# Audio tower on eight cores: where TensorE's dummy matmuls stand, the order in both norms, and one wait of VectorE

## The chip, the cores and the metric

The kernel runs on all 8 cores of one Trainium2 chip, in two dies of four cores (0 to 3, 4 to 7). Each core computes four of the 32 sequences; nothing passes between cores. The metric is the device time in microseconds of the slowest core.

## The reference

```python
y = relu(einsum('btk,ok->bto', windows_of_5(x), W) + b)        # x: 32 x 500 x 64, y: 32 x 496 x 128
y = (y - mean(y, (0, 1))) * rsqrt(var(y, (0, 1)) + eps) * gamma + beta
h = y + attention(layernorm(y))
h = h + lstm(layernorm(h))

# attention: q, k, v = gelu(x Wq + bq), ...; 8 heads of 16, 496 positions
o = softmax(q k' / 4) v
return gelu(o Wo + bo)

# lstm, per step t: four sets of gate weights; the set is chosen by an argmax
logits = [h, c, x_t] @ W_sel.T + b_sel
g = (x_t @ W_ih[s].T + h @ W_hh[s].T + b_ih[s] + b_hh[s])  for s = argmax(logits)
i, f, g, o = split(g)
c = sigmoid(f) * c + sigmoid(i) * tanh(g)
h = sigmoid(o) * tanh(c)
```

## The kernel before, in words

The program is written out by hand for the five engines, in five blocks. Between two blocks stands a barrier: no engine begins the next block before all have ended the last. Inside a block each engine has its list of instructions in program order, and semaphores tie them together.

*Conv* (TensorE: PE). All 32 sequences on every core, since the batch norm takes its mean over all of them. ScalarE applies the relu, VectorE gathers statistics. PE ends with CONV_FILL = 12 dummy matmuls: 128 x 512 of zeros (`busy`) into a bank that nobody reads.

*First norm and projections.* For each of the core's four sequences n: `centred(n)` multiplies by a centring matrix, ScalarE squares, `variance(n)` takes the mean over channels in four matmuls with one column each, ScalarE takes the square root (std), VectorE the reciprocal, `spread(n)` turns the result into a row for all 128 partitions (bank `wide`), ScalarE copies it to SBUF (`take_rstd`), VectorE multiplies (`normed`). Then q, k and v are projected (`project`), ScalarE takes the Gelu, VectorE and GpSimd split q and k into bfloat16 parts, and `turn_v` transposes v through one bank, which VectorE empties (`copy_v`). Sync stacks the parts of q and k by DMA, 12 loads for a sequence, as soon as they are ready. NORM_FILL = 6 dummies stand at the start of PE's list. The Gelu table is loaded by hand behind the last std.

*Attention.* For each sequence there are 8 half steps h (a piece c of 124 queries and a half j of the heads), each with four k: 128 steps of the same kind. `scores` (one matmul, 96 x 496) gives the scores of a head, of which VectorE takes the row maximum; GpSimd splits the four maxima into three parts, `max_rows` brings them into rows of the stacked q, ScalarE copies them; `scores_t` (four matmuls) gives the same scores transposed and less the maximum, ScalarE takes the exponential, `times_v` (four matmuls, two k later) multiplies by v and sums. `turn` and `turn_back` transpose the result and, scaled, back. `seq` weaves these together: scores run two half steps ahead. At the start stand ATTN_FILL = 24 dummies in a row (line 654), then the eight `scores` of the first two half steps, then `max_rows(0, 0)`. The scores have two banks, so that each but the first two waits for the row maximum of the last but one.

*Second norm.* `wo` (the output projection), Gelu, the sum into Y, a table load for Sqrt, and then the same as in the first norm, into the recurrence's input `xz`. Its `keep_clock(n)` issues n dummies: two behind `wo`, one behind each `centred`, four behind the last `variance`, one behind each `spread`, four at the end.

*Recurrence.* 496 steps; the first 7 stand written out, then a loop of 8 steps runs. In step t PE multiplies h by the state weights of all four sets (`state_part`), ahead of them c's logits (`c_logits`). ScalarE takes from the logits by how much a set is behind, and the tanh of the gates; VectorE makes the selection `sel`, the products `vv` (forget) and `uu` (input), and their sum `c2`. PE picks the chosen set and turns the rows (`turn`, `turn_o`), and brings c of all sets into rows for the next step (`c_rows`, from `c2`). ScalarE takes tanh of c (`tc`) and copies c (`cs`), VectorE writes the new h into a ring of 8 slots (`hs`, line 1181), which the next step's matmuls wait for. Every four steps GpSimd adds h and Y for the output (`add_out`). Before h is written over a slot of the ring, the addition that read it must be done: in steps t = 8, 12, ..., 492 VectorE waits for `s_add`, right ahead of its wait for the tanh (lines 1179 and 1180). PE's list starts with ENTRY_FILL = 16 dummies, behind waits for the weights and for `place`, a matrix that VectorE first copies in this block; ScalarE's list starts with the load of the Tanh table.

## Time and profile before

| | us |
|---|---|
| three runs | 1458.95, 1474.15, 1491.43 |
| median | 1474.15 |
| the profiled execution, its own time | 1471.01 |
| its span, slowest core (5) | 1469.2 |
| spans of the eight cores | 1444.6 to 1469.2 |
| granted TensorE clock, mean over the span | 0.964 (core 5) to 0.982 (core 3) |
| PE busy | 1415.3 (96%) |
| DVE busy, ACT busy, POOL busy | 630.4, 709.2, 115.2 |

The span goes from a core's first instruction to its last; what lies around it is 1.8 us. PE is TensorE's matmul side, PEld its weight loads, DVE VectorE, ACT ScalarE, POOL GpSimd, SP Sync. Matmuls are pipelined, and their ends are modelled: a busy PE is not one at its peak. The granted clock is a share of 2.4 GHz.

On core 5 the conv goes on to 82 us, the first norm to 118, attention from 118 to 304, the second norm to 322, the recurrence to the end.

### The profile page before, as it was taken

The numbers are of one execution on the slowest core, as the hardware profiler recorded it, in microseconds if no ns is written. First come the engines' busy times: TensorE is split into PE (matmuls) and PEld (weight loads), VectorE is DVE, ScalarE is ACT, GpSimd is POOL, SyncE is SP. The second block draws the span as 40 slices with busy tenths as digits, with TensorE's granted clock in tenths as the row PEclk, the third lists the DMA queues.
The fourth block names the chain that finished last, engine by engine and source line by source line (L and its number), as shares of the span: only waits on it lengthen the run. The fifth ranks groups of instructions, "written<-read, shape, count | busy, mean of one in ns | idle before, by whom it ended". The sixth has DMA issues, their size and how long they took to land.

```text
span 1469.2 us, 105609 instructions; the slowest of 8 cores (1444.6 to 1469.2 us)
## 1 busy us (share of the span) xinstructions
PE 1415.3 (96%) x48394; PEld 1065.3 (73%) x48394; DVE 630.4 (43%) x2784; ACT 709.2 (48%) x3749; POOL 115.2 (8%) x467
## 2 busy tenths in 40 slices
PE   7997999988999999999999999999999999999999
PEld 3344666656777777777777777777777777777777
DVE  1255447723444444444444444444444444444443
ACT  2252447754444444444444444444444444444444
POOL 3011111200000000000000000000000000000000
PEclk9996559999999999999999999999999999999999
DMA  9225033000000000000000000000000000000000
GB/s 216 92 27 58 1 43 44 2 2 5 0 2 0 2 0 2 0 2 0 2 0 2 0 2 0 2 0 2 0 2 0 2 0 2 1 1 2 0 2 2
DMA packets 13273, 19.39 MB, mean 13 GB/s; under 512 B 2284, under 2 KB 10620, under 8 KB 12924
## 3 DMA queue, kind: packets, MB, share of 16 engines
q1 hardware_dynamic: 13180, 18.38, 7.0%
q8 instruction: 30, 0.49, 0.1%
q14 instruction: 63, 0.52, 0.1%
HBM read 11.27 MB, written 1.02 MB: 8 GB/s over the span
## 4 chain that ended last, share of the span: by engine, by line
PE 73%; issue 3%; ACT 2%; DVE 0%; POOL 0%; POOLq 0%; DVEq 0%
PE g_ig L1014 15%; PE g_lf L1032 14%; PE g_lf L1014 12%; PE g_lf L1027 8%; PE g_o L1021 7%; PE cr L1042 7%; PE g_ig L979 4%; PE g_lf L979 2%; PE g_o L986 2%; PE g_o L1037 2%; ACT tc L1145 2%; ACT cs L1147 1%; PE g_ig L972 0%; PE g_o L972 0%; PE g_lf L972 0%
## 5 line engine op out<-in xcount | busy, mean ns | idle before, releaser
L1014 PE MATMUL g_ig<-wh,hs 128*16 128x128 f32 (+3 forms) x7920 | 309.2, 273 | 1.0 <-issue 1.0
L1162 DVE TENSOR_SCALAR sel<-kc,behind 128x8 f32<-128x8 f32 x495 | 114.1, 231 | 424.5 <-ACT over L1134 424.5
L1134 ACT ACTIVATE over<-g_lf 128x4 f32<-128x4 f32 x495 | 86.3, 174 | 349.0 <-PE g_lf L1014 349.0
L1014 PE MATMUL g_lf<-wh,hs 128*16 128x68 f32 (+3 forms) x7920 | 215.6, 226 | 0.9 <-DVE hs L1181 0.5
L1021 PE MATMUL g_o<-wh,hs 128*16 128x128 f32 (+3 forms) x3960 | 200.0, 273 | 0.7 <-issue 0.7
L1014 PEld LDWEIGHTS g_ig<-wh,hs 128*16 128x16 f32 (+3 forms) x7920 | 197.8, 100 | 1.8 <-issue 1.6
L1145 ACT ACTIVATE tc<-g_lf 128x4 f32<-128x4 f32 x496 | 85.8, 173 | 203.1 <-PE g_lf L1032 203.0
L1138 ACT ACTIVATE tig<-g_ig 128x128 f32<-128x128 f32 x496 | 137.9, 278 | 35.6 <-PE fill L1063 4.3
L1042 PE MATMUL cr<-c,sel 128*24 128x64 f32 (+3 forms) x3960 | 153.1, 226 | 1.0 <-issue 1.0
L1181 DVE SCALAR_TENSOR_TENSOR hs<-g_o,tc 128x4 f32<-128x4 f32 x496 | 80.4, 162 | 167.5 <-ACT tc L1145 165.0
L1027 PEld LDWEIGHTS g_lf<-wc,cs 128*16 128x16 f32 (+3 forms) x3960 | 68.0, 97 | 103.7 <-ACT cs L1147 103.6
L1032 PEld LDWEIGHTS g_lf<-sel,vv 128*32 128x32 f32 x3960 | 92.8, 107 | 67.0 <-DVE sel L1162 28.5
L1142 ACT ACTIVATE to<-g_o 128x128 f32<-128x128 f32 x496 | 137.7, 278 | 1.0 <-PE g_o L1021 1.0
L1172 DVE SCALAR_TENSOR_TENSOR uu<-tig 128x64 f32<-128x64 f32 x496 | 112.0, 226 | 55.5 <-ACT tig L1138 7.8
L1014 PEld LDWEIGHTS g_lf<-wh,hs 128*16 128x16 f32 (+3 forms) x7920 | 126.9, 99 | 10.9 <-DVE hs L1181 0.7
L1027 PE MATMUL g_lf<-wc,cs 128*16 128x4 f32 (+3 forms) x3960 | 114.0, 175 | 19.2 <-ACT cs L1147 0.3
L1032 PE MATMUL g_lf<-sel,vv 128*32 128x4 f32 x3960 | 121.8, 179 | 1.4 <-DVE vv L1167 1.0
L1032 PE MATMUL g_lf<-sel,uu 128*32 128x4 f32 x3960 | 121.8, 183 | 1.3 <-issue 0.8
L1176 DVE TENSOR_TENSOR c<-uu,vv 128x64 f32<-128x64 f32 x495 | 111.2, 225 | 17.0
L724 DVE TENSOR_REDUCE nm<-s 124x1 f32<-124x496 f32 x128 | 85.7, 674 | 74.8 <-PE s L580 74.1
L1021 PEld LDWEIGHTS g_o<-wh,hs 128*16 128x16 f32 (+3 forms) x3960 | 114.1, 100 | 1.1 <-issue 0.9
L1037 PE MATMUL g_o<-sel,to 128*32 128x4 f32 x3960 | 111.5, 173 | 1.1 <-issue 1.0
(161 smaller groups left out, 1982.3 us busy)
## 6 DMA issues: line engine op xcount, KB each, us to landing
X<-x_dram SPq DMA_DIRECT2D x31, 250.0 KB, 12.0
q_stack<-parts SPq DMA_DIRECT2D x24, 124.0 KB, 4.7
k_stack<-parts SPq DMA_DIRECT2D x24, 124.0 KB, 6.8
wx<-w_ih_dram SPq DMA_DIRECT2D x1, 1040.0 KB
wh<-w_hh_dram SPq DMA_DIRECT2D x1, 1040.0 KB
out_dram<-ob SPq DMA_DIRECT2D x15, 64.0 KB, 1.6
kc<-consts_dram SPq DMA_DIRECT2D x1, 282.0 KB, 19.2
aw<-attn_w_dram SPq DMA_DIRECT2D x1, 256.0 KB, 19.0
```

Of the source, the lines that this page charges most:

```text
L1014: made.append(nc.tensor.matmul(bank[32 * s:32 * s + m, 0:n], hs[:, at:at + m], wh[:, s, half, cols], start=False, stop=True, skip_group_ch ...
L1021: last = nc.tensor.matmul(bank[32 * s:32 * s + m, 0:C], hs[:, at:at + m], wh[:, s, :, O], start=False, stop=True, skip_group_check=True)
L1027: return [nc.tensor.matmul(g_lf[t // GROUP % 2][32 * s:32 * s + m, 0:S], cs[:, at:at + m], wc[:, s, :], start=False, stop=False, skip_grou ...
L1032: return [nc.tensor.matmul(bank[32 * q:32 * (q + 1), :], stat[:, 32 * (q % 2):32 * (q % 2 + 1)], which[:, q // 2:ROW:2], start=False, stop ...
L1037: return [nc.tensor.matmul(bank[32 * q:32 * (q + 1), :], stat[:, 32 * q:32 * (q + 1)], which[:, 0:ROW:2], start=False, stop=True, skip_gro ...
L1042: return [nc.tensor.matmul(cr[32 * s:32 * s + m, 0:HF], spread, stat[:, :], start=True, stop=True) for s in range(S)]
L1138: nc.scalar.activation(tig[:, :], ig[:, 0:2 * HF], ACT.Tanh).then_inc(s_tig, 1)
L1142: nc.scalar.activation(to[:, :], o[:, 0:C], ACT.Tanh).then_inc(s_to, 1)
L1145: nc.scalar.activation(tc[:, :], chosen_c(t), ACT.Tanh).then_inc(s_hin, 1)
L1162: nc.vector.tensor_scalar(sel[tt][:, ROW * nxt:ROW * (nxt + 1)], const(K_PICK)[:, ROW * tt:ROW * (tt + 1)], behind[:, 0:1], 0.5, ALU.is_gt ...
L1172: nc.vector.scalar_tensor_tensor(uu[:, :], tig[:, 0:HF], 1.0, tig[:, HF:2 * HF], ALU.add, ALU.mult).then_inc(s_u, 1)
L1176: nc.vector.tensor_tensor(c2[:, :], uu[:, :], vv[:, :], ALU.add).then_inc(s_c2, 1)
```

## The change

- CONV_FILL stays; NORM_FILL goes from 6 to 2, ATTN_FILL from 24 to 4, ENTRY_FILL from 16 to 2.
- First norm, PE: the third `centred` stands ahead of the first `variance`, the fourth ahead of the second; ScalarE: the first `take_rstd` stands behind the last std. 8 dummies ahead of the third `turn_v`, 14 ahead of the last, 6 behind it.
- Attention, PE: two dummies behind each of the eight first scores; `max_rows(0, 0)` behind the sixth of them; 5, 3 and 4 dummies around the last transposes.
- Second norm: the dummies behind `wo`, behind each `centred` and behind each `spread` go; 16 stand at the end. ScalarE loads the Tanh table behind the last std, no longer at the recurrence's start.
- `place` is copied by GpSimd in the first block.
- VectorE's wait for `s_add` stands ahead of `c2`'s wait, no longer ahead of `hs`'s.

```diff
-CONV_FILL, NORM_FILL, ATTN_FILL = 12, 6, 24
+CONV_FILL, NORM_FILL, ATTN_FILL = 12, 2, 4
...
+                nc.gpsimd.tensor_copy(place[:, :], const(K_PLACE)[0:BROWS, :]).then_inc(s_pl, 1)
+                pool.wait_ge(s_pl, 1)
...
-                for _ in range(NORM_FILL):
-                    nc.tensor.matmul(vtp[:, :], busy[:, 0:C], busy[:, :], start=True, stop=True)
+                def keep_clock(n):
+                    for _ in range(n):
+                        nc.tensor.matmul(wide[:, :], busy[:, 0:C], busy[:, :], start=True, stop=True)
+
+                keep_clock(NORM_FILL)
                 centred(0)
                 centred(1)
+                centred(2)
                 variance(0)
-                centred(2)
+                centred(3)
                 variance(1)
                 spread(0)
-                centred(3)
                 variance(2)
                 variance(3)
                 spread(1)
...
+                    if n == B - 1:
+                        keep_clock(8)
                     if n >= 1:
                         turn_v(n - 1)
+                keep_clock(14)
                 turn_v(B - 1)
+                keep_clock(6)
...
                 std(1)
-                take_rstd(0)
                 square(3)
                 std(2)
                 std(3)
+                take_rstd(0)
                 nc.scalar.preload_act_table(ACT.Gelu)
...
+                keep_clock(f_bank, ATTN_FILL)
                 for h in range(2):
                     for k in range(NCH):
                         scores(0, h, k, 0)
-                max_rows(0, 0)
+                        keep_clock(f_bank, 2)
+                        if h == 1 and k == 1:
+                            max_rows(0, 0)
...
                 turn_back(B * NCH - 2)
+                keep_clock(t_bank[0], 5)
                 turn(B * NCH - 1)
+                keep_clock(t_bank[0], 3)
                 turn_back(B * NCH - 1)
+                keep_clock(t_bank[0], 4)
...
                 for n in range(B):
                     wo(n)
-                keep_clock(2)
                 for n in range(B):
                     centred(n)
-                    keep_clock(1)
                     if n >= 1:
                         variance(n - 1)
                 variance(B - 1)
                 keep_clock(4)
                 for n in range(B):
                     spread(n)
-                    keep_clock(1)
-                keep_clock(4)
+                keep_clock(16)
...
                 std(B - 1)
+                nc.scalar.preload_act_table(ACT.Tanh)
                 for n in range(B):
                     take_rstd(n)
...
-            ENTRY_FILL = 16
+            ENTRY_FILL = 2
...
-                nc.scalar.preload_act_table(ACT.Tanh)
...
-                nc.vector.tensor_copy(place[:, :], const(K_PLACE)[0:BROWS, :]).then_inc(s_pl, 1)
...
                     if t:
 
+                        if tt == 0 and t >= RING:
+                            dve.wait_ge(s_add, t // GROUP - 1)
                         dve.wait_ge(s_u, t + 1 if t < RING - 1 else (t + 1) % RING + 1)
                         nc.vector.tensor_tensor(c2[:, :], uu[:, :], vv[:, :], ALU.add).then_inc(s_c2, 1)
 
-                    if tt == 0 and t >= RING:
-                        dve.wait_ge(s_add, t // GROUP - 1)
                     dve.wait_ge(s_hin, 2 * (t + 1))
```

PE's list at the passage from the first norm to attention, before (`vt_ps` is the bank of v's transposes, `f` the one the dummies write, `s` scores, `m` the rows of maxima, `t` transposed scores):

```order
L366 MATMUL ln_cen<-XH,aw 128x496
L373 MATMUL vt_ps<-kc,qkv 124x128 x8
L319 UNCONDITIONAL_BRANCH
L572 UNCONDITIONAL_BRANCH
L654 MATMUL f<-busy 128x512 x24
L580 MATMUL s<-k_stack,q_stack 124x496 x8
L589 MATMUL m<-idb,mp 3x124 x4
L580 MATMUL s<-k_stack,q_stack 124x496
L599 MATMUL t<-q_stack,k_stack 124x124 x4
```

The same place now, as far as the second of the eight first scores (six more follow in the same way, with `m` behind the sixth):

```order
L370 MATMUL ln_cen<-XH,aw 128x496
L382 MATMUL ln_wide<-busy 128x512 x8
L377 MATMUL vt_ps<-kc,qkv 124x128 x4
L382 MATMUL ln_wide<-busy 128x512 x14
L377 MATMUL vt_ps<-kc,qkv 124x128 x4
L382 MATMUL ln_wide<-busy 128x512 x6
L323 UNCONDITIONAL_BRANCH
L583 UNCONDITIONAL_BRANCH
L666 MATMUL f<-busy 128x512 x4
L591 MATMUL s<-k_stack,q_stack 124x496
L666 MATMUL f<-busy 128x512 x2
L591 MATMUL s<-k_stack,q_stack 124x496
```

The dummies stand on both sides of the barrier and between the scores, 28 ahead of it and 20 behind it, where there were 24 in a row.

VectorE's list in one step of the recurrence with the wait for the additions (`group_added`), before:

```order
L1162 TENSOR_SCALAR sel0<-kc,behind 128x8 [waits modules_behind]
L1167 SCALAR_TENSOR_TENSOR vv<-tf,cr 128x64 [waits crep_ready,f_tanh]
L1172 SCALAR_TENSOR_TENSOR uu<-tig 128x64 [waits ig_tanh]
L1176 TENSOR_TENSOR c2<-uu,vv 128x64 [waits u_ready]
L1181 SCALAR_TENSOR_TENSOR hs<-g_o0,tc 128x4 [waits chosen_o_and_c_tanh_ready,group_added]
```

And now:

```order
L1174 TENSOR_SCALAR sel0<-kc,behind 128x8 [waits modules_behind]
L1179 SCALAR_TENSOR_TENSOR vv<-tf,cr 128x64 [waits crep_ready,f_tanh]
L1184 SCALAR_TENSOR_TENSOR uu<-tig 128x64 [waits ig_tanh]
L1190 TENSOR_TENSOR c2<-uu,vv 128x64 [waits u_ready,group_added]
L1193 SCALAR_TENSOR_TENSOR hs<-g_o0,tc 128x4 [waits chosen_o_and_c_tanh_ready]
```

The instruction with two waits is now the sum of c, one place earlier.

PE's list from the end of the second norm into the recurrence, now (before, `ln_idle` stood once behind each four of `ln_wide` and five times at the end, and `fill` 16 times):

```order
L798 MATMUL ln_idle<-busy 128x512 x4
L825 MATMUL ln_wide<-kc,ln_sd 128x124 x16
L798 MATMUL ln_idle<-busy 128x512 x16
L781 UNCONDITIONAL_BRANCH
L978 UNCONDITIONAL_BRANCH
L982 MATMUL fill<-busy 128x512 x2
L1123 MATMUL cr<-busy 128x64
```

The 16 dummies stand ahead of the barrier, two behind it.

## Rows read from the trace of the kernel before

**Rows 1.** Cores: span and mean granted TensorE clock

```profile
core 3: 1444.6 us, clock 0.982
...
core 5: 1469.2 us, clock 0.964
core 6: 1455.3 us, clock 0.970
```

**Rows 2.** The page: granted clock in 40 slices of 36.7 us, in tenths

```profile
PEclk9996559999999999999999999999999999999999
```

**Rows 3.** Windows of core 5, PE: length, busy (matmuls), granted clock, DMA share, GB/s

```profile
110.30:113.70 3.40, 0.62 (x4) 1.00 1.18 122
117.10:123.90 6.80, 5.75 (x15) 0.50 1.20 121
127.40:130.80 3.40, 2.48 (x7) 1.00 0.04 6
130.80:226.30 95.50, 95.44 (x773) 0.50 0.13 17
```

**Rows 4.** Windows of core 5, the scores matmul (L580) alone

```profile
140.00:220.00 80.00, 29.82 (x46) 0.50 0.15 20
230.00:285.00 55.00, 21.88 (x54) 1.00 0.25 30
```

**Rows 5.** Windows of core 3, PE

```profile
126.00:270.00 144.00, 142.71 (x1834) 0.91 0.19 25
270.00:312.00 42.00, 37.25 (x472) 0.80 0.00 1
```

**Rows 6.** Timeline of core 5 around attention's start: start, length, engine, line

```profile
105.70 3.73 SPq L316 DMA_DIRECT2D k_stack<-parts  x6
...
118.22 8.27 PE L654 MATMUL f<-busy 128*128 128x512 bf16 x24 [1.05 <-PEq L319]
...
126.33 0.58 PE L580 MATMUL s<-k_stack,q_stack 96*124 96x496 bf16 x2
126.74 4.82 DVE L724 TENSOR_REDUCE nm<-s 124x1 f32<-124x496 f32 x8 [8.84 <-PE s L580]
...
131.84 0.68 PE L599 MATMUL t<-q_stack,k_stack 99*124 99x124 bf16 x4
```

**Rows 7.** DMA issues: KB each, median us to landing

```profile
k_stack<-parts SPq DMA_DIRECT2D x24, 124.0 KB, 6.8
```

**Rows 8.** Timeline of core 5 around the recurrence's start

```profile
317.17 1.23 ACT L847 ACTIVATE ln_rb<-ln_wide 128x496 f32<-128x496 f32 x2 [1.05 <-PE ln_wide L806]
...
317.78 3.73 DVE L873 TENSOR_TENSOR xz<-ln_cen,ln_rb 128x496 f32<-128x496 f32 x4 [1.45 <-ACT ln_rb L847]
...
321.84 0.27 DVE L1152 CAST place<-kc 72x128 bf16<-72x128 f32 x1 [0.32 <-PEq L762]
...
322.39 3.61 PE L967 MATMUL fill<-busy 128*128 128x512 bf16 x16 [2.16 <-DVE place L1152]
...
327.39 0.28 ACT L1138 ACTIVATE tig<-g_ig 128x128 f32<-128x128 f32 x1 [4.31 <-PE fill L1063]
...
338.46 0.20 PE L1032 MATMUL g_lf<-sel,uu 128*32 128x4 f32 x3 [0.80 <-issue]
```

**Rows 9.** Timeline of core 5, DVE: h in a step with the wait, and next

```profile
700.27 0.16 DVE L1181 SCALAR_TENSOR_TENSOR hs<-g_o,tc 128x4 f32<-128x4 f32 x1 [0.38 <-ACT tc L1145]
...
702.54 0.16 DVE L1181 SCALAR_TENSOR_TENSOR hs<-g_o,tc 128x4 f32<-128x4 f32 x1 [0.31 <-ACT tc L1145]
```

**Rows 10.** The same stretch, PE: c's rows and c's logits

```profile
702.28 0.31 PE L1042 MATMUL cr<-c,sel 128*24 128x64 f32 x8
702.63 0.23 PE L1027 MATMUL g_lf<-wc,cs 128*24 128x4 f32 x8
```

**Rows 11.** Windows of core 6, the scores matmul (L580) alone

```profile
131.90:169.50 37.60, 14.52 (x22) 0.50 0.01 1
190.00:255.00 65.00, 25.62 (x56) 0.81 0.28 36
```

More of the change, by code:

```diff
@@ L108, in audio_tower @@
         bp = sb("bp", [BROWS, BGATES], bf16)
+        place = sb("place", [BROWS, C], bf16)
+        s_pl = sem("place_ready")
         w_sel = sb("w_sel", [C, 3, S])
@@ L651, in seq, with keep_clock @@
                                 turn_back(u - 2)
-                for _ in range(ATTN_FILL):
-                    nc.tensor.matmul(f_bank[:, :], busy[:, 0:C], busy[:, :], start=True, stop=True)
+                def keep_clock(bank, n):
+                    for _ in range(n):
+                        nc.tensor.matmul(bank[:, :], busy[:, 0:C], busy[:, :], start=True, stop=True)
+                keep_clock(f_bank, ATTN_FILL)
                 for h in range(2):
@@ L881, in audio_tower @@
             LOOPS = T // RING
-            place = sb("place", [BROWS, C], bf16, on=p)
             ob = [sb(f"ob{i}", [C, SPAN, B], on=p) for i in range(2)]
@@ L893, in audio_tower @@
             cr, fill = ps("cr", on=p), ps("fill", on=p)
-            s_pl = sem("place_ready")
             s_ig, s_m, s_f, s_o = sem("ig_ready"), sem("modules_behind"), sem("logits_f_ready"), sem("o_ready")
```

## The prediction

> **What bounds the kernel now.** I first asked for all cores, since the time is that of the slowest. They lie between 1444.6 and 1469.2 us, and the order follows the granted TensorE clock: core 3 has 0.982, core 5 has 0.964 [rows 1]. Every core runs the same instructions on data of the same shape, so I looked for where the clock differs. The page's clock line is full but for slices 4 to 6, between about 110 and 220 us [rows 2]: the end of the first norm and the first half of attention. Windows of core 5 show it step by step [rows 3]. Between 110.3 and 113.7 us PE worked 0.62 us, waiting for copies, and the clock fell to half (1.2 of 2.4 GHz). It stayed at half through most of the row of 24 dummies, rose at 123.9, and fell again at 130.8, after 3.4 us in which PE had only scores, each waiting for a row maximum. Then it stayed at 0.50 for 95.5 us, although PE's busy share was full all the time. What that costs is read from the scores matmul, of which there is one in each of attention's 128 steps: 46 in 80 us at half, 54 in 55 us at full [rows 4], 0.575 and 0.982 steps per us. So a microsecond at half costs 1 - 0.575/0.982 = 0.41 us, and core 5 loses 95.5 x 0.41 = 39.5 us. Core 3 checks it: its mean clock from 126 to 270 us was 0.91 [rows 5], 26 us at half, 70 us less than core 5, which at 0.41 is 29 us; its span is only 24.6 us shorter, but its clock fell again at attention's end and in the second norm (mean 0.80 from 270 to 312 us, 17 us at half, 7 us of loss [rows 5]), which core 5's (no 0.5 in these slices [rows 2]) did not.
>
> After that comes the recurrence, from 327 us to the end, a chain over 496 steps; from one hidden state to the next it is 702.54 - 700.27 = 2.27 us [rows 9]. There the timeline of a step says what an edit is worth.
>
> **The change, part by part**, for core 5, against the profiled execution: 1471.0 us, of which the span is 1469.2 and 1.8 lies around it. (The median shown is 1474.2, 3 us above it.)
>
> *Attention's first scores.* The row of 24 dummies lasted from 118.2 to 126.3 us [rows 6]. The first stack of q and k was issued from 105.70 to 109.4 us, and such a load lands 6.8 us after issue (median) [rows 7], so at about 116: the dummies alone held the scores back. Now 4 are left, 4 x 0.216 = 0.9 us (a dummy at full clock is 0.216 us, from 16 in 3.61 us with 0.2 us of tail [rows 8]). Each of the 8 scores gets two dummies: 3 x 0.216 = 0.65 us, beside a row maximum of 4.82/8 = 0.60 us [rows 6]; so they hide but for 0.05 us each, and attention's first transposed scores come about 5.4 us after the first score, as before (126.3 to 131.84 [rows 6]). The six dummies behind the last transposes end about 0.3 us after VectorE's last copy and delay the stage's end by that. Sum: 118.5 + 0.9 + 5.4 = 124.8 instead of 131.84, -7.0; I take -6.7, as the row maxima for the first half start a little tighter. If the clock is at half there, a score with its dummies takes 1.29 us: then -3. Bounds -7 and -3.
>
> *The clock.* PE is now never without matmuls from the last projection (110 us) to the first transposed scores: 8, 14 and 6 dummies (28 x 0.216 = 6 us) stand in the 7 us in which it waited, and two behind each score in the stretch after which it fell. What ran in the stretches at 1.00 of attention was the same mix at the same pace as here. I take it that the clock does not fall on any core: -39.5 us for core 5. The other end is 0.
>
> *First norm.* Two dummies instead of six let the centring start 0.7 us earlier; the third centring now stands ahead of the first variance. But ScalarE's first copy of the spread rstd now waits for the fourth std, and the Gelu table load stays behind it: the first Gelu comes when it came. 0, within -0.3 and +0.6; VectorE, ScalarE and GpSimd then bound the stage as before.
>
> *Entry into the recurrence.* PE ran 16 dummies from 322.39 us, behind a wait for place, which VectorE copied from 321.84; the first step's tanh started at 327.39 [rows 8]. Two are left (-14 x 0.216 = -3.0) and place is copied on GpSimd at the kernel's start, where it is idle (-0.3). The Tanh table load moves from 321.8 into the second norm, ahead of the copies of rstd; ScalarE waited 1.05 us for PE just there [rows 8], PE's first spread comes earlier without four dummies of 0.216 us ahead of it, and the 1.28 us of the load then end about when ScalarE started its copy before; cost 0, at most 0.4. Against it, 16 dummies (3.5 us) behind the last spread may end up to 0.8 us after VectorE's last product at 317.78 + 3.73 = 321.5 [rows 8]; I count 0.1 of it. Sum -3.2. There is one way to lose it: PE stood 0.80 us at 338.46 on "issue", waiting for nothing shown [rows 8]; some such stalls in the first steps could grow. Bounds -4 and 0.
>
> *The wait for additions.* The hidden state's instruction on VectorE follows the tanh of c. In a step with the extra wait VectorE stands idle 0.38 us between c's sum and h, in the next step 0.31 us, both ended by the tanh of c [rows 9]. The tanh comes at the same place, so the second wait of an instruction costs 0.07 us, on the path (h is what the next step's matmuls wait for), in 122 steps: t = 8, 12, ..., 492. Moved to c's sum, the wait delays the sum by as much. The sum's reader is c's rows on PE at 702.28; the next matmul, c's logits, comes at 702.63, 0.35 us later, as it waits for ScalarE's copy of c [rows 10]. The rows are issued in less than half of that, so 0.07 us fit. The additions themselves are done steps earlier, and what is queued behind the sum on VectorE, h, has 0.31 us of idle time. So -122 x 0.07 = -8.5; if the margin isn't there, 0.
>
> *Tails.* The 5, 3 and 4 dummies stand behind matmuls that wait for other engines; the last four, 0.9 us, run beside ScalarE's last store. Cost 0.3 (in the 0.8 us of the entry's bound), gain 0 for core 5. In the second norm, though, seven dummies between centring and variance go, where ScalarE loads its Sqrt table. There core 3's clock fell even with them. I add 3.5 us, half of core 3's 7, for a fall there on some core (bounds 0 and 7).
>
> Sum: 1471.0 - 39.5 - 6.7 - 3.2 - 8.5 + 3.5 = 1416.6. All full-clock cores come to about the same: core 3 by the same terms 1444.6 + 1.8 - 10.7 - 18.4 - 7 + 3.5 = 1413.8. Forecast 1417, own range 1408 to 1425.
>
> **The rivals.**
> *13/16 clock.* Core 6 ran at 0.81 of the clock in attention: 56 steps in 65 us, 0.862 per us, 0.12 us lost per us [rows 11]. It was not the slowest, as half the clock cost core 5 more. Its 37.6 us at half (22 steps [rows 11]) go over to 0.81: -37.6 x (0.41 - 0.12) = -10.9. So 1455.3 + 1.8 - 10.9 - 18.4 + 3.5 = 1431. For: it was there in the one execution that was traced. Against: core 5, of the same die, had 1.00 over the same stretch [rows 4], and what the change adds multiplies zeros. The Trainium skill (TensorE: Matmul & The Clock Gate, Part 1) says that three cores of a die with dense matmuls take the whole die to 13/16, and that zeros don't; by it all eight cores would pay 0.12 us in each of the 128/0.862 = 148 us of attention, 18 us, and the time would be 1435. This trace agrees in the level, but not in that the whole die has it.
> *The clock falls all the same*, a step or two into attention, where times-v isn't there yet, and stays at half for some 26 to 96 us as on cores 3 and 5. Then only 18.4 us are gained: 1471.0 - 18.4 = 1453; 1441 if the longest stay is 30 us shorter than core 5's.
> *The margin of c's sum isn't there:* 1417 + 8.5 = 1425.5, within the first case's neighbourhood.
> *Slower.* The dummies that kept PE busy ahead of the recurrence stand now before the barrier. If the clock enters the recurrence at half and stays, each microsecond costs up to 0.41: the gain of 54 us is gone after 132 us. At 200 us: 1417 + 82 = 1499. For: it stayed at half for 95 us in attention with PE full. Against: core 3, 17 us at half between 270 and 312 us [rows 5], still came to the shortest span, so it was not at half in the recurrence, and 18 dummies stand ahead of it.
>
> **How the numbers follow.** Clock holds on all cores, with or without c's margin: 0.60. 13/16 on some: 0.24. Falls in attention: 0.13. Slower: 0.03. A measurement of this kernel tells about 2% from no change: faster is below 1444.7. The first two cases are (0.84), and a sixth of the third (0.02); the rest of it is within 2%. For 8 in 10 the range goes from 1405 to 1440.
>
> **What would show it.** Right: all eight cores at 1.00 (or 0.81) from 110 to 260 us, spans within 5 us but for those at 0.81; one step of attention per 1.02 us from the start; first transposed scores near 125 us; 0.31 us of VectorE idle ahead of h in every step; 2 dummies and then the first tanh 1.6 us behind them. Wrong: 0.50 after the first scores; a PE wait for c's sum ahead of c's rows that pushes c's logits; more "issue" in the first 14 steps.

## The result, and the profile after

| | before | after |
|---|---|---|
| runs beside each other | 4, 1459.0 to 1491.4, median 1467.7 | 4, 1420.7 to 1422.4, median 1420.9 |
| ratio of after to before, 95% interval | | 0.972 (0.967 to 0.976) |
| the profiled execution's own time | 1471.0 | 1420.8 |
| its slowest core, span | 5, 1469.2 | 6, 1419.0 |
| spans of the eight cores | 1444.6 to 1469.2 | 1413.4 to 1419.0 |

The forecast was 1417, so the kernel came out 4 us slower than that and 50 us faster than the profiled execution of before. Some executions have a pair or a whole die of cores at a granted clock of 0.81 for a stretch, and the times of single runs below are, where nothing else is said, those of the other executions.

As before, all cores come first (span, mean granted clock):

```profile
core 1: 1413.4 us, clock 0.998
...
core 5: 1414.6 us, clock 0.997
core 6: 1419.0 us, clock 0.994
```

They now lie within 5.6 us, where there were 24.6 [rows 1]. Still, core 6 has a lower clock than core 1. The page's clock line (40 slices of 35.5 us) shows one slice under 9, the eighth, where there were three between 5 and 6 [rows 2]:

```profile
PEclk9999999899999999999999999999999999999999
```

Windows of core 5, PE (length, busy, granted clock, DMA share, GB/s), from the first norm through attention:

```profile
93.40:100.20 6.80, 5.88 (x20) 0.50 0.00 0
110.30:117.10 6.80, 6.63 (x29) 1.00 1.19 123
121.00:127.30 6.30, 6.14 (x32) 1.00 1.19 122
127.30:259.00 131.70, 131.49 (x1839) 1.00 0.21 26
```

Three readings. The two stretches at which the clock fell before ([rows 3], from 110.3 and 127.4 us) are at 1.00. Attention, from its first transposed scores to its last store, lasts 131.7 to 131.8 us on every core, all of it at 1.00; before it was 142 to 172. And there is a new stretch at 0.50, from 93.4 us, in the first norm, where before had 1.00. All eight cores have it, for 3.4 or 6.8 us. The scores matmul alone, of core 5:

```profile
140.00:195.00 55.00, 22.12 (x54) 1.00 0.24 31
```

54 in 55 us, the pace that before had at full clock [rows 4]. Windows of core 6 show what made it the slowest:

```profile
94.80:101.60 6.80, 5.88 (x17) 0.50 0.00 0
...
268.80:279.10 10.30, 10.06 (x42) 0.50 0.00 0
```

It is at half for 10.3 us in the second norm as well. From the last store of attention to the first hidden state it takes 27.3 us; core 5, whose clock did not fall there, takes 23.0 (before: 25.0 on cores 5 to 7, which did not fall either). Cores 1, 2 and 4, with 3.4 us at half, take 24.4.

One fall of before is gone, too. There cores 0 to 4 fell to half at attention's end, between 272 and 291 us, for 3.4 or 6.8 us; from the last store of attention to the first hidden state core 4 took 28.0 us, and the cores without any fall 25.0. In after, with 12 dummies around the last transposes, no core falls there. No run takes these 12 out alone, so it is not shown that they are the cause.

Attention's start on core 6, every instruction that sets the pace (start, length):

```profile
121.97 0.37 PE L591 MATMUL s<-k_stack,q_stack 96*124 96x496 bf16 x1
122.61 0.37 PE L591 MATMUL s<-k_stack,q_stack 96*124 96x496 bf16 x1
...
125.19 0.37 PE L591 MATMUL s<-k_stack,q_stack 96*124 96x496 bf16 x1
...
126.16 0.38 PE L600 MATMUL m<-idb,mp 124*3 124x124 bf16 x4 [0.16 <-POOL mp L574]
126.47 0.42 PE L591 MATMUL s<-k_stack,q_stack 96*124 96x496 bf16 x1
...
128.02 0.39 PE L610 MATMUL t<-q_stack,k_stack 99*124 99x124 bf16 x4
```

One score with its two dummies takes 0.64 us, the predicted 0.65, while from the sixth score to the seventh it is 1.28: the rows of maxima stand between them and wait for GpSimd's last part. The first transposed scores come 6.05 us after the first score; before it was 5.51 [rows 6], with the maxima behind the eighth.

The entry into the recurrence on core 5, from attention's last store on:

```profile
258.76 0.27 ACT L706 ACTIVATE XH<-f 128x124 f32<-128x124 f32 x1 [1.48 <-PE f L636]
259.89 3.56 PE L804 MATMUL ln_wide<-XH,aw 128*128 128x496 f32 x8 [0.30 <-PEq L525]
...
271.81 1.28 ACT L873 ACT_TABLE_LOAD   x1
272.21 1.01 PE L825 MATMUL ln_wide<-kc,ln_sd 124*128 124x124 f32 x8
273.10 1.06 ACT L863 ACTIVATE ln_rb<-ln_wide 128x496 f32<-128x496 f32 x2
273.72 3.75 DVE L890 TENSOR_TENSOR xz<-ln_cen,ln_rb 128x496 f32<-128x496 f32 x4 [1.72 <-ACT ln_rb L863]
274.75 3.62 PE L798 MATMUL ln_idle<-busy 128*128 128x512 bf16 x16
278.92 0.59 PE L982 MATMUL fill<-busy 128*128 128x512 bf16 x2 [0.55 <-PEq L781]
280.90 0.28 ACT L1152 ACTIVATE tig<-g_ig 128x128 f32<-128x128 f32 x1 [4.55 <-PE fill L1078]
```

From the last store's end (259.03) to the second norm's first matmul are 0.86 us, with the last four dummies in between; before it was 0.31 (303.55 to 303.86). The first copy of rstd (273.10) starts on the end of the Tanh table load (273.09), 0.89 us behind the first of its matmuls (272.21); before it started 0.63 us behind it (316.54 to 317.17). PE's 16 dummies end at 278.37, VectorE's last product at 277.47, and the barrier waits for the later of them. Between the two dummies and the first tanh are 1.98 us from start to start; with 16 it was 5.0 [rows 8].

Three steps of the recurrence, DVE of core 5, the middle one with the wait for the additions:

```profile
659.05 0.16 DVE L1193 SCALAR_TENSOR_TENSOR hs<-g_o,tc 128x4 f32<-128x4 f32 x1 [0.32 <-ACT tc L1159]
...
660.51 0.23 DVE L1184 SCALAR_TENSOR_TENSOR uu<-tig 128x64 f32<-128x64 f32 x1
660.84 0.23 DVE L1190 TENSOR_TENSOR c<-uu,vv 128x64 f32<-128x64 f32 x1
661.31 0.17 DVE L1193 SCALAR_TENSOR_TENSOR hs<-g_o,tc 128x4 f32<-128x4 f32 x1 [0.24 <-ACT tc L1159]
...
663.57 0.16 DVE L1193 SCALAR_TENSOR_TENSOR hs<-g_o,tc 128x4 f32<-128x4 f32 x1 [0.31 <-ACT tc L1159]
```

From h to h it is 2.26 us each time. In the step with the wait c's sum starts 0.10 us behind `uu`'s end, not 0.03, and the idle time ahead of h is 0.07 us shorter than in the others, where before it was 0.07 longer [rows 9]. From the first h to the last it takes 1127.7 to 1130.7 us, median of the cores 1128.7, where it took 1135.8 to 1138.6, median 1137.0.

For core 5 the stages add up so: first transposed scores 131.8 to 127.3 us (-4.5), attention 171.7 to 131.8 (-39.9), second norm and entry 25.0 to 23.0 (-2.0), recurrence 1137.6 to 1130.0 (-7.6), the rest -0.6; together 1469.2 - 1414.6 = 54.6.

### The profile page after: what moved, and what is told of

Its sections match the earlier page's. It is cut to its first block, busy times and chain, and to the rows that moved or that the text cites. A ratio compares the mean times of both kernels' runs of the same rounds, so it can differ in the third digit from the quotient of the medians.

```text
span 1419.0 us, 105644 instructions; the slowest of 8 cores (1413.4 to 1419.0 us)
## 1 busy us (share of the span) xinstructions
PE 1377.7 (97%) x48409; PEld 1049.8 (74%) x48414; DVE 628.3 (44%) x2783; ACT 707.6 (50%) x3749; POOL 115.4 (8%) x468
## 4 chain that ended last, share of the span: by engine, by line
PE 75%; issue 2%; ACT 2%; DVE 0%; POOL 0%; POOLq 0%; DVEq 0%
PE g_ig L1029 15%; PE g_lf L1047 15%; PE g_lf L1029 12%; PE g_lf L1042 8%; PE g_o L1036 8%; PE cr L1057 7%; PE g_ig L994 4%; PE g_lf L994 2%; PE g_o L1001 2%; PE g_o L1052 2%; ACT tc L1159 2%; ACT cs L1161 1%; PE g_ig L987 1%; PE g_o L987 1%; PE g_lf L987 0%
## 5 line engine op out<-in xcount | busy, mean ns | idle before, releaser
L1152 ACT ACTIVATE tig<-g_ig 128x128 f32<-128x128 f32 x496 | 137.6, 277 | 36.7 <-PE fill L1078 4.9
L966 POOL TENSOR_TENSOR ob<-hs,Y 128x16 f32<-128x16 f32 x124 | 28.8, 232 | 1023.6 <-PE g_lf L1029 1015.3
```

Source lines behind the costliest of these rows:

```text
L1152: nc.scalar.activation(tig[:, :], ig[:, 0:2 * HF], ACT.Tanh).then_inc(s_tig, 1)
```

## The experiments

Kernels 1 to 4, 5 to 8, 9 to 11 and 12 ran on four chips, each time with the kernel before beside them. The changed kernel ("after") stood beside 9 to 11 alone, as kernel 10, and took 1420.7 to 1421.2 us there; kernels 1 to 8 are compared with runs of it that did not stand beside them.

**1. The score dummies taken away; 2. nothing but them.** Theory: what keeps the clock up in attention is the two dummies behind each of its eight first scores. The rival was that the dummies ahead of them do it, or that the clock falls later. Kernel 1 is after without the line

```diff
                         scores(0, h, k, 0)
-                        keep_clock(f_bank, 2)
```

> The changed kernel without the two dummies behind each of attention's first eight scores (16 dummies less), all else as changed. My theory: these hold the clock where it fell before. Then the clock falls to 0.50 again within some 10 us of the first score on most cores, stays there for 20 to 100 us, and the slowest core gains 10 to 40 us over the changed kernel's 1420.9: 1431 to 1460 us. Rival: the row of 24 in front and the wait ahead of it were the trouble, and the dummies in the first norm's tail and the earlier start suffice: the clock stays at 1.00 and the time is 1420 us, within 2.

Three runs took 1437.9 to 1441.0 us; ratio to before 0.982 (0.977 to 0.988). A fourth took 1470.1, over the expected range, with core 1 alone 36 us longer than any other, at a mean clock of 0.955. It was not traced; at 0.41 for each microsecond at half, 36 us would be some 90 us more at half, an estimate. In the trace the clock fell on every core between 123.7 and 126.2 us, and stayed at half for 27 to 55 us. Core 4:

```profile
120.30:124.30 4.00, 2.24 (x8) 1.00 1.14 123
124.30:178.90 54.60, 54.25 (x432) 0.50 0.05 6
```

PE worked 2.24 of the 4.00 us ahead of the fall, and then 54.25 of 54.60: as before, a full PE did not bring the clock back for a long time. Kernel 2 is before with

```diff
                         scores(0, h, k, 0)
+                        for _ in range(2):
+                            nc.tensor.matmul(f_bank[:, :], busy[:, 0:C], busy[:, :], start=True, stop=True)
```

> The kernel before with one edit: two dummies behind each of the first eight scores; the row of 24 and max_rows stay where they were. My theory: the clock, at full after the row of 24, stays there through attention on all cores; the time is 1467.7 less some 35 us, 1428 to 1440, and attention's steps run at 0.98 per us. Rival (the clock needs the edits ahead of attention too, or falls in the first steps of the loop all the same): 0.50 for 20 to 100 us in attention and 1455 to 1475 us.

1437.4 to 1440.6 us, ratio 0.982 (0.977 to 0.988). Attention took 131.7 to 132.1 us on all cores. Core 5:

```profile
113.70:120.50 6.80, 3.67 (x11) 0.50 1.20 121
...
130.70:262.40 131.70, 129.45 (x1827) 1.00 0.20 25
```

The fall in the first norm's tail is still there, the one in attention is gone. So 16 dummies of 0.216 us bring attention to its 131.7 us, and neither the dummies at the first norm's end nor the shorter row ahead is needed for it. Six of the eight cores still fall at attention's end, as five did in before.

**3. Before with the two waits of h in the other order; 4. after with its wait back at h.** Theory: the 0.07 us in every fourth step are the second wait of one instruction; rival: they are the place of the wait.

```diff
-                    if tt == 0 and t >= RING:
-                        dve.wait_ge(s_add, t // GROUP - 1)
                     dve.wait_ge(s_hin, 2 * (t + 1))
+                    if tt == 0 and t >= RING:
+                        dve.wait_ge(s_add, t // GROUP - 1)
```

> The kernel before with VectorE's two waits ahead of the new h written in the other order: the tanh of c first, the additions second. The semaphore that the instruction itself waits for is then the tanh's. Theory: what costs 0.07 us is not the wait's place but that the late semaphore is taken by an instruction of its own and the next is issued behind it. Then the gap from tanh's end to h is 32 ns in all steps and the recurrence (first to last h) takes 1129.5 us, 8.1 less than 1137.6, as in the changed kernel. Rival: any second wait ahead of h costs 0.07 us: 1137.6 us. The time itself lies where the clock's fall in attention puts it, 1450 to 1475 us.

Two runs, 1461.3 and 1476.5 us, ratio 1.003 (0.992 to 1.013): attention, 142 to 172 us here by how long the clock stays at half, buries everything. The trace tells. The idle time ahead of h is 0.31 us in every step, DVE of core 5 (two of five in a row, all alike; the one at 699.05 has the wait for the additions):

```profile
696.79 0.16 DVE L1181 SCALAR_TENSOR_TENSOR hs<-g_o,tc 128x4 f32<-128x4 f32 x1 [0.31 <-ACT tc L1145]
699.05 0.16 DVE L1181 SCALAR_TENSOR_TENSOR hs<-g_o,tc 128x4 f32<-128x4 f32 x1 [0.31 <-ACT tc L1145]
```

and the recurrence takes 1127.0 to 1130.3 us, median 1128.0: 9.0 us less than before, with both waits still on h. So it is not that an instruction has two waits, but which of them comes last in program order. With the late one (the tanh) written first, the additions' wait costs nothing. Kernel 4 is after with `s_add` where it was, ahead of `s_hin`:

```diff
-                        if tt == 0 and t >= RING:
-                            dve.wait_ge(s_add, t // GROUP - 1)
                         dve.wait_ge(s_u, t + 1 if t < RING - 1 else (t + 1) % RING + 1)
...
+                    if tt == 0 and t >= RING:
+                        dve.wait_ge(s_add, t // GROUP - 1)
                     dve.wait_ge(s_hin, 2 * (t + 1))
```

> The changed kernel with the wait for the additions back ahead of the new h, in the old order. Theory: 122 steps are 0.07 us longer and nothing else moves: recurrence 1137.7 instead of 1129.5 us, time 1429 us (8 more than 1420.9). Rival: part of the 8 us came from elsewhere in the recurrence (the Tanh load or place gone from its start): the time is 1421 to 1426.

1430.8 to 1432.5 us, ratio 0.977 (0.973 to 0.982), 10.4 us above after where 8 were expected; the recurrence takes 1137.2 to 1140.9, median 1137.9, which is 9.2 of them, and where the other 1.2 lie stays open. DVE of core 5, a step with the wait and the next:

```profile
696.02 0.16 DVE L1193 SCALAR_TENSOR_TENSOR hs<-g_o,tc 128x4 f32<-128x4 f32 x1 [0.38 <-ACT tc L1159]
698.28 0.16 DVE L1193 SCALAR_TENSOR_TENSOR hs<-g_o,tc 128x4 f32<-128x4 f32 x1 [0.31 <-ACT tc L1159]
```

**5. Six dummies again at the first norm's start; 6. its old order.** What makes the clock fall at 93 us? Kernel 5 asks whether it is the shorter row of dummies.

```diff
-CONV_FILL, NORM_FILL, ATTN_FILL = 12, 2, 4
+CONV_FILL, NORM_FILL, ATTN_FILL = 12, 6, 4
```

> The changed kernel fell to 0.50 in the first norm, at 93 to 97 us on all cores, for 3.4 or 6.8 us, which the kernel before did not; VectorE's last copy of the norm ends at 118.1 to 120.4 us there, 117.2 to 118.5 in the kernels with the old norm. This kernel is the changed one with 6 dummies at the norm's start instead of 2. Theory (it is the order, with variances and a spread, all small, in a row): the clock falls here too, and the norm ends 0.5 us later than in the changed kernel: 1421.5 us. Rival (it is the missing four dummies): no 0.50 before 110 us, norm's end near 118, time 1418.5 to 1420.

1421.1 to 1424.5 us, ratio 0.972 (0.969 to 0.976); 0.50 on all cores all the same, from 95.7 to 98.8 us on. VectorE's last copy ends at 120.0 to 121.9 us, median 121.0 against 119.0 in after: 2 us later, not the expected 0.5, which stays open. Kernel 6 puts back the order of centrings, variances and the first copy of rstd:

```diff
 centred(0)
 centred(1)
-centred(2)
 variance(0)
-centred(3)
+centred(2)
 variance(1)
 spread(0)
+centred(3)
 variance(2)
...
 std(1)
+take_rstd(0)
 square(3)
 std(2)
 std(3)
-take_rstd(0)
```

> The changed kernel with the first norm's old order on PE (the third centring behind the first variance, the fourth behind the first spread) and on ScalarE (the first copy of rstd behind the second std); 2 dummies at its start, as changed. Theory (the order makes the clock fall): no 0.50 before 110 us, VectorE's last copy at 117 to 118 us, time 1418.5 to 1420, 1.5 to 2.5 less than the changed kernel. Rival (the four dummies less make it fall): 0.50 from 93 to 97 us on, 1421 or more.

Two runs took 1417.9 and 1419.1 us. Seven of eight cores have no 0.50 in the first norm, and it ends at 116.0 to 117.7 us on them, where after has 118.1 to 120.4. PE's lists show the place. In after (core 5, the clock fell at 93.4):

```profile
91.62 0.93 PE L350 MATMUL ln_cen<-kc,ln_sq 128*124 128x1 f32 x8
92.40 0.62 PE L359 MATMUL ln_wide<-kc,ln_sd 124*128 124x124 f32 x4
92.86 2.86 PE L350 MATMUL ln_cen<-kc,ln_sq 128*124 128x1 f32 x16
96.64 1.06 PE L359 MATMUL ln_wide<-kc,ln_sd 124*128 124x124 f32 x4 [0.92 <-ACT ln_rb L424]
```

With the old order (kernel 9 below, same lists as 6 here) a centring of 496 columns stands between:

```profile
92.30 0.62 PE L359 MATMUL ln_wide<-kc,ln_sd 124*128 124x124 f32 x4
92.76 1.00 PE L344 MATMUL ln_cen<-Y,kc 128*128 128x496 f32 x2
93.59 1.86 PE L350 MATMUL ln_cen<-kc,ln_sq 128*124 128x1 f32 x16
```

In after the fourth centring is drawn forward, so 28 matmuls without a wide one follow each other, and then PE waits 0.92 us for ScalarE. The old order takes this fall away, six dummies do not: it is the order, not the fill. Which half, PE's or ScalarE's, no run separates; in the trace of after the clock falls ahead of PE's wait for ScalarE on cores 0, 2, 5 and 6 and behind it on the other four, so on those four, by the trace, PE's own order was enough.

The shorter fill may have a price of its own. With the old order and 2 dummies some cores fall earlier, at 88 to 89 us, for 3.4 us: core 6 here, and in kernels 9, 11 and 12 four more, 5 of 32 cores in all. With the old order and 6 dummies (before, kernels 2 and 3) none of 24 does. That is too few to call it shown, and no run has 6 dummies with all else of kernel 9.

**7. The second norm's dummies back.** After with

```diff
+                keep_clock(2)
                 for n in range(B):
                     centred(n)
+                    keep_clock(1)
```

> In the changed kernel the clock fell in the second norm on seven of eight cores, and from attention's end to the first h it took 23.0 us on the core without a fall, 24.4 with 3.4 us at half and 27.3 with 10.2. This kernel is the changed one with the dummies behind wo (2) and behind each centring (1 each) back; the 16 at the end stay. Theory (their lack makes it fall): no 0.50 in the second norm on most cores, 23.0 to 23.8 us, time 1417 to 1418.5. Rival (it fell on core 3 with them, so it falls here too): 27 us on some core, time 1421.

Three runs took 1419.3 to 1420.0 us, ratio 0.970 (0.968 to 0.973): 1 us won. The trace is of an execution of 1442.5 us, with cores 4 to 7 at 0.81 elsewhere. In it the second norm and entry take 23.4 us on six cores, and two still have a fall, for 3.4 and 10.2 us. The gain is less than expected; the fall in the first norm is still there on every core, and kernel 9 asks what both together are worth.

**8. Sixteen dummies at the recurrence's start.** After with

```diff
-            ENTRY_FILL = 2
+            ENTRY_FILL = 16
```

> The changed kernel with 16 dummies at the recurrence's start instead of 2. Theory: 14 x 0.216 = 3.0 us are on the path: from attention's end to the first h 3.0 us more on each core with the same clock, recurrence as long as in the changed kernel, time 1424. Rival (the saved time is given back in the first steps, where PE stands on issue): the first h comes 3 us later but the recurrence is 1 to 3 us shorter, time 1421 to 1423.

Two runs took 1425.1 and 1425.3 us, 1 more than expected. On core 6, which did not fall in the second norm:

```profile
279.68 3.61 PE L982 MATMUL fill<-busy 128*128 128x512 bf16 x15 [0.55 <-PEq L781]
284.68 0.28 ACT L1152 ACTIVATE tig<-g_ig 128x128 f32<-128x128 f32 x1 [7.58 <-PE fill L1078]
```

5.0 us from the first dummy to the tanh, against 1.98 in after: 3.0 us for 14 dummies, all on the path. From attention's last store to the first h it is 26.1 us where after has 23.0. The recurrence stays at 1128.2 to 1130.7 us (1127.7 to 1130.7 in after), so nothing is given back as stalls.

**9. Both norms; 10. after again; 11. without the first norm's tail dummies.** 9 is after with the edits of 6 and 7 together, 10 is after itself on the same chip.

> The kernel after with the first norm's old order of variances and rstd and the second norm's old dummies behind the output projection and behind each centring. Theory (each norm loses what its clock loses there, and nothing else): no 0.50 ahead of 110 us on nearly all cores, the first norm ends at 116 to 118 us instead of 118 to 120.4, the second norm and entry take 23 to 24.5 us on most cores; time 1415 to 1417.5, 4 us under after. Rival (a fall is only put off and comes back later in the same stage, so that the slowest core keeps it): 1419 to 1421, like after.

> The kernel after unchanged, so that the others of this job stand beside it on one chip. Expected 1420.5 to 1422.5; 0.50 in the first norm between 93 and 101 us on all cores, attention 131.7 to 131.8 us from its first transposed scores to its end on every core.

Four runs of kernel 9 took 1414.5 to 1416.7 us, and its median over all six is 1415.6; four of after took 1420.7 to 1421.2. The ratios to before, 0.971 (0.957 to 0.985) and 0.970 (0.964 to 0.976), don't tell them apart, as before went from 1461 to 1537 us on this chip, and two of kernel 9's six runs (1433.5, 1434.2) had a pair of cores at a mean clock of 0.98. But the four times of the one lie at least 4 us under the four of the other. By the traces the two differ as expected. Only core 6 of kernel 9 has any 0.50 ahead of its last microseconds, 3.4 us from 89.0, and its first norm ends 2.0 us behind the next slowest core's, which makes it the slowest; the second norm and entry take 23.4 us on all eight. Windows of core 7, first norm, start, attention, second norm and entry:

```profile
87.20:116.20 29.00, 26.93 (x123) 1.00 0.57 65
116.20:124.00 7.80, 7.35 (x37) 1.00 1.20 121
124.00:255.70 131.70, 131.49 (x1838) 1.00 0.21 27
255.70:279.30 23.60, 21.55 (x195) 1.00 0.01 2
```

It is the fastest kernel of this study. Kernel 11 is kernel 9 without the dummies around the last transposes of v:

```diff
-                    if n == B - 1:
-                        keep_clock(8)
...
-                keep_clock(14)
                 turn_v(B - 1)
-                keep_clock(6)
```

> The kernel of both norms, and besides without the 8, 14 and 6 dummies around the first norm's last transposes of v. Theory: PE waits there for copies as in the kernel before, the clock falls to 0.50 at about 110 to 114 us and is still there when attention's first scores come; with two dummies behind each score it rises before or soon after the first transposed scores, which come 2 to 4 us later than with the dummies; attention then at 1.00, time 1418 to 1420. Rival A (without them the clock stays at half into attention, as before): attention 140 us or more on some cores, time 1428 or more. Rival B (the tail dummies do nothing, the score dummies do all): time as the kernel of both norms, 1415 to 1417.5, the first transposed scores up to 0.5 us earlier.

1418.8 to 1420.0 us, ratio 0.969 (0.965 to 0.973). The clock fell on all cores at 112.7 to 115.5 us. Core 4:

```profile
110.00:115.30 5.30, 0.63 (x4) 1.00 1.14 124
115.30:122.20 6.90, 4.95 (x14) 0.51 1.14 123
...
126.90:258.70 131.80, 131.53 (x1838) 1.00 0.18 25
```

It rose before the first transposed scores, and attention took 131.8 us. Counted from VectorE's last copy of v these come 0.8 to 1.5 us later than in kernel 9, less than the 2 to 4 expected. The rest of the 4 us is a surprise: cores 1 and 2 fell in the second norm, for 10.2 us, and took 27.6 and 27.7 us for it, with the same instructions there as in kernel 9, where no core fell. On both the stage began 1 to 2 us later than on the same core of kernel 9, but kernel 9's core 6 began later still (258.95) and did not fall. So dummies that keep the clock up in one execution need not in the next; what decides it is open.

**12. Eleven instead of 16 dummies at the second norm's end**, in kernel 9.

```diff
-                keep_clock(16)
+                keep_clock(11)
```

> The kernel of both norms with 11 instead of 16 dummies behind the second norm's last spread. In that kernel the 16 end 0.9 us behind VectorE's last product (278.64 against 277.74 us on core 6), and the barrier waits for them. Theory (they hold the barrier back by what stands over): five dummies of 0.216 us are 1.1 us, of which 0.9 is on the path, so from the last store of attention to the first h 22.5 us instead of 23.4 on all cores, recurrence 1127 to 1130 as before, time 1414.5 to 1415 where the kernel of both norms had 1414.5 to 1416.7. Rival (the stalls in fetching PE's instructions take the place, or the clock falls there without them): 23.2 us or more, or 0.50 near 278 us; time as before or above.

All six runs had cores at 0.81 (the best took 1421.5 us), so its time says nothing. In its trace cores 4 to 7 had none of it: 22.5 us from attention's last store to the first h on each of them, where kernel 9 has 23.4. PE and DVE of core 6:

```profile
273.90 3.76 DVE L892 TENSOR_TENSOR xz<-ln_cen,ln_rb 128x496 f32<-128x496 f32 x4 [1.72 <-ACT ln_rb L865]
274.93 2.54 PE L798 MATMUL ln_idle<-busy 128*128 128x512 bf16 x11
```

The dummies end at 277.47, the product at 277.66: the 0.9 us are real, and on these four cores no fall came. Cores 0 and 1, of the die at 0.81, fell for 3.4 us from 271 on, inside that stage. Whether the whole kernel gains by them stays open.

## Why the prediction was right, and where it missed

- **The clock in attention** (-39.5 forecast, -39.9 measured on core 5). Right in mechanism, place and size: 95.5 us at half times 0.41. Kernels 1 and 2 show that it is the score dummies; the 28 at the first norm's end, which the prediction counts beside them, are not needed for it (kernels 2 and 11).
- **The first norm** (0 forecast, within -0.3 and +0.6; +1.6 measured on core 5). This is the step that failed. The term asks what the order does to the first Gelu and not what it does to the clock, and "I take it that the clock does not fall on any core" was argued for the stretch from 110 us to attention's end alone, where it held on all eight cores. Ahead of it, at 93 to 96 us, the clock fell on all eight. Core by core the norm ends 1.0 to 3.0 us later than in kernel 9 where that one has no fall, core 5's 2.5 us later. Kernels 5 and 6 show that it is the order.
- **Attention's start** (-6.7 forecast, -4.5 measured, of which 1.6 is that the first norm ends later; -6.1 by itself). The 0.65 us of a score with its dummies held (0.64). Two terms were mis-sized: the maxima behind the sixth score hold the seventh by 0.6 us, which I counted as nothing ("about 5.4 us after the first score, as before"), and the six last dummies put 0.9 us between VectorE's last copy and the next block where before had 0.3, so that they cost 0.55 and not 0.3. The two misses are 0.9 us together, of which the step from -7.0 to -6.7 had covered 0.3. Kernel 9, which starts with the same lists and no fall, has its first transposed scores at 124.7 us on core 5, where 124.8 was forecast; but that is by a first norm that ends 0.9 us earlier than before, which I had at 0. Two misses cancel there.
- **Entry** (-3.2 forecast, -2.0 measured on core 5). The 14 dummies are worth 3.0 us (kernel 8). The term that was mis-sized is what stands against them: the 16 dummies stand 0.9 us over VectorE's product where I counted 0.1 (kernel 12). The rest is read from the timelines of core 5, and no run tests it alone: the Tanh table load costs about 0.3 us where I counted 0; the last dummies behind attention delay the second norm by 0.55 us (0.86 against 0.31), for which the sum had nothing and only the bounds 0.3; and without the dummies between its centrings the second norm's last std comes 0.35 us sooner, which I had at nothing as well. -3.2 + 0.8 + 0.3 + 0.55 - 0.35 = -1.9, against -2.0; the last two nearly cancel, which is luck. The rival of growing stalls fell.
- **The wait** (-8.5 forecast, -8.3 by the medians of the cores, +9.2 with it put back). The margin of c's rows was there. The reason given, "the second wait of an instruction costs 0.07 us", was too coarse: kernel 3 has both waits on h and pays nothing.
- **The fall in the second norm** (+3.5 forecast, +4.2 on the slowest core, 27.25 - 23.05). It came, and not on some core but on seven. The 3.5 was half of the 7 us that core 3 had lost before, weighed by how likely a fall seemed, so that it comes near the 4.2 is in part luck. The dummies that the change takes out there (six, not the seven of the prediction) kept it away on most cores: with them 2, 0, 2 and 2 of eight cores fall (kernels 7, 9, 11 and 12), without them seven and eight (after and kernel 10), four in kernel 6.
- **The sum.** Core 6 of after against core 5 of before and the terms: the first norm +2.3, the start +0.6, attention -0.4, the entry +1.2, the fall in the second norm +0.7, the recurrence +0.4 (1129.4 us) and the microseconds behind it -0.6. Together 4.2, which is 1420.8 - 1416.6.
- **The rivals.** 0.81 was on no core in the four runs of after. That is in part luck: of six more runs of the same kernel (kernel 10) two had a whole die at a mean clock of 0.95 to 0.96 and took 1448.9 and 1449.9 us, more than the 1431 of that rival. Half clock did not stay in attention, nor enter the recurrence; in kernels 5 and 8 three cores had it there, for 3.4 or 6.8 us, and it did not stay. The margin rival fell as well.

## What to carry to other kernels

When a clock gate sets a stage's time, ask of every reordering what it does to the row of matmuls just there, not only what it does to the path: one reordering on PE and ScalarE took back 2 of the 50 us. Here the fill that paid stood between the few matmuls that waited, two dummies behind each, and a fill ahead of a barrier cost what it stood over the last of the other engines' work. On eight cores a fall counts in full as soon as one core has it: each norm mended alone gave 1 to 3 us, both together 6.

## What the runs showed of the hardware that was not expected

- Of two waits on one VectorE instruction, the order in which they are written decided over 0.07 us: with the late semaphore written last h starts 0.10 us after the tanh's end, with the late one first 0.03 (medians of the traces of before and kernel 3, core 5).
- How long the clock stays at half is not the same for the same instructions: 27.3, 41.0 and 54.6 us on the eight cores of one execution (kernel 1), while PE was busy all the time; in the norms 3.4, 6.8, 10.2 or 13.6 us.
- The clock can fall with PE busy without a break. Ahead of core 5's fall at 93.4 us in after it was busy for 6.68 of 6.68 us, the last 1.6 of them with matmuls of one and of 124 columns alone:

```profile
86.72:93.40 6.68, 6.68 (x36) 1.00 0.02 4
```

- 0.81 came and went while the work stayed the same. In kernel 12 all four cores of one die had it, from 262 to 421 us, the other die not (core 0):

```profile
274.80:420.50 145.70, 138.47 (x5278) 0.81 0.01 2
500.00:600.00 100.00, 98.50 (x4105) 1.00 0.01 2
```

  The Trainium skill (TensorE: Matmul & The Clock Gate, Part 1) says that a third core with dense matmuls takes the whole die to 13/16 and that it holds while the load lasts. Here the level and the whole die agree, but it ended while PE went on as before (98.50 of 100 us busy at 1.00), and the other die did the same work without it. In kernel 7's trace two cores of a die had it from 1182 to 1343 us, in the recurrence, which took 1138.8 us on one of them, 9.3 more than the median of the six others: 0.06 us for each microsecond, half of what before paid in attention. Each stay at 0.81 in the traces, with the stretches at half inside it, lasted 158 to 161 us, whether it began in the conv (kernel 7, cores 4 and 5), in the first norm (before, cores 6 and 7), in the second norm (kernel 12) or in the recurrence.
